# Attention output stages with one reciprocal of compact denominators, and a causal evacuation in two halves

## What was changed

1. In an output stage the denominators are no longer loaded repeated over 16 partitions for each chunk. All of them (32 x 1024 values) are loaded once, compact, as a tile `ou_c` of 128 x 256 (1, 2 or 4 transfers for window, full and causal). VectorE takes one reciprocal of that tile. The result is written to DRAM, `r_scr`, twice over (2, 4 or 4 transfers), and for each chunk read back as `ou_r`, each row of 512 broadcast to 8 partitions: 256 KB for a chunk, as large as the load of the denominators it replaces.
2. ScalarE and GpSimd have no work left in an output stage: no logarithm, exponential or Newton correction. VectorE adds both the second and the third part, and makes z with one multiplication. Its order is first_two(c), add(c - 2), third(c), z(c).
3. On SyncE's queue the compact transfers come first, then the parts of chunk 0, then (behind a wait for the reciprocal) the write back, the parts of chunk 1, and (behind a wait until the write has landed) the broadcast load of chunk 0; from there on parts and broadcast load of each chunk.
4. Causal attention copies its sums in two instructions of 64x512: queries 0 to 511 in the body of step 4, queries 512 to 1023 after step 7. In the first value step of a pair, TensorE waits for the copy of each half just ahead of that half's matmul. ScalarE's wait for a free buffer stands ahead of the first copy.

```diff
@@ geometries
-        g["evacs"] = 3 if mode == "window" else 1
+        g["evacs"] = {"window": 3, "full": 1, "causal": 2}[mode]
@@ attn_pe, value_step
-                elif t == 0:
+                elif t == 0 and g["packed"]:
                     pe.wait_ge(S["oev"], at(g["before"]["oev"] + (l * U + g["slots"] * i + j)))
...
                 for half, c0, c1 in halves:
+                    if t == 0 and g["mode"] == "causal":
+                        pe.wait_ge(S["oev"], at(g["before"]["oev"] + 2 * (l * U + g["slots"] * i + j) - 1 + half))
                     o, columns = sums(half, c0)
@@ attn_act
-                    ins = act.activation(z.rearrange("p (s r) -> p s r", s=8),
-                                         bank[0:Z_ROWS, 6:8, :].rearrange("p a b -> p (a b)").rearrange(
-                                             "p (r s) -> p s r", s=8), ACT.Copy)
+                    half = t // 4
+                    ins = act.activation(z.rearrange("p (s h r) -> p h s r", s=8, h=2)[:, half, :, :],
+                                         bank[0:Z_ROWS, 6 + half, :].rearrange("p (r s) -> p s r", s=8), ACT.Copy)
...
+                    if g["mode"] == "causal" and t == 4:
+                        sums(i, j, 3)
@@ output stages
-        def out_act(act, S, l, parts=True):
...
-        def out_pool(pool, S, l, parts=True):
...
+            def inverse_in(c):
+                b, g = c // 2, c % 2
+                if scramble:
+                    rows = r_scr.rearrange("u e t -> (u e t)").rearrange("(b m n c) -> b m n c", b=B, m=2, c=CH
+                                                                         )[b, g].unsqueeze(1).broadcast_to([2 * H, H, CH])
...
+                sp.dma_start(ou_r[:, c % OR, :], rows).then_inc(S[f"inv{c % OR}"], 16)
+
+            for dst, src in sums:
+                sp.dma_start(dst, src).then_inc(S["sums"], 16)
+            rows_in(0)
+            sp.wait_ge(S["rec"], at(l + 1))
+            for dst, src in back:
+                sp.dma_start(dst, src).then_inc(S["back"], 16)
+            rows_in(1)
+            sp.wait_ge(S["back"], at(2 * l + (2 if not parts else 6 if scramble else 4), 16))
             for c in range(NCH):
+                if c >= 2:
+                    rows_in(c)
+                inverse_in(c)
@@ out_dve
+            v.wait_ge(S["sums"], at(l + (1 if not parts else 2 if project else 5), 16))
+            settled(v)
+            v.reciprocal(ou_c, ou_c).then_inc(S["rec"], 1)
+            for c in range(NCH + 2):
+                if parts and c < NCH:
+                    first_two(c)
+                if c >= 2:
+                    add(c - 2)
+                if parts and c < NCH:
+                    third(c)
                 if c < NCH:
-                    raw(c)
-                if 1 <= c <= NCH:
-                    z(c - 1)
+                    z(c)
```

More of the change, by code:

```diff
@@ L1287, in sums @@
                 act.wait_ge(S["pv"], at(step_no(g, l, i, j, t + 1)))
-                if t == 0 or g["mode"] != "window":
+                if t == 0 or g["mode"] == "full" or (g["mode"] == "causal" and t == 3):
                     act.wait_ge(slot_sem(S, "z", j),
@@ L1458, in build @@
         ou_n2 = take([OR, CH])
-        ou_d = take([OR, CH])
+        ou_r = take([OR, CH])
         ou_z = take([OR, CH])
[L1461 to L1464, removed]
+        ou_c = take([U * T // P])
+        OU_NAMES = ["rec", "n1", "n2", "z", "mm", "x"]
+        OU_DMA = ["sums", "back", "in0", "in1", "in2", "in3", "inv0", "inv1", "inv2", "inv3"]
@@ L1466, in out_in, with out_inverse @@
         def out_in(S, l, c, parts):
             uses = NCH // OR
-            before = 2 * uses * (LAYERS if parts else l) + (4 * uses * (l - LAYERS) if parts else 0)
-            return S[f"in{c % OR}"], at(before + (4 if parts else 2) * (c // OR + 1), 16)
+            before = uses * l + (2 * uses * (l - LAYERS) if parts else 0)
+            return S[f"in{c % OR}"], at(before + (3 if parts else 1) * (c // OR + 1), 16)
+        def out_inverse(S, l, c):
+            return S[f"inv{c % OR}"], at(NCH // OR * l + c // OR + 1, 16)
@@ new lines, in out_sums @@
+        def out_sums(l, scramble, parts):
+            if scramble:
+                sums = scrambled(z_scr[3]).rearrange("(b x y m) s h r -> x y h b (m s) r", x=2, y=2, m=2)
+                back = r_scr.rearrange("u e t -> (u e t)").rearrange("(n e x c) -> e x n c", n=U * 2, e=2, x=2)
+                into = [(ou_c[64 * x:64 * (x + 1), y * P:(y + 1) * P], sums[x, y, 0, :, :, :])
+                        for x in range(2) for y in range(2)]
+                return into, [(back[e, x], ou_c[64 * x:64 * (x + 1), :]) for e in range(2) for x in range(2)]
+            if parts:
+                into = [(ou_c[64 * a:64 * (a + 1), :],
+                         z_packed[4 * a + 3].rearrange("(u d) (q t) -> d u q t", d=HD, q=2)[0, :, :, :]) for a in range(2)]
+                back = r_scr.rearrange("u e (a q t) -> e a u q t", a=2, q=2)
+                return into, [(back[e, a], ou_c[64 * a:64 * (a + 1), :]) for e in range(2) for a in range(2)]
+            else:
+                sums = z_scr[3].rearrange("u d (q t) -> d u q t", q=4)[0, :, :, :]
+                back = r_scr.rearrange("u e (q t) -> e u q t", q=4)
+            return [(ou_c, sums)], [(back[e], ou_c) for e in range(2)]
@@ L1472, in out_sp, with rows_in @@
         def out_sp(sp, S, l, scramble=False, parts=True):
-            for c in range(NCH):
+            sums, back = out_sums(l, scramble, parts)
+            def rows_in(c):
                 b, g, s = c // 2, c % 2, S[f"in{c % OR}"]
@@ L1476, in out_sp @@
                     sp.wait_ge(S["z"], at(l * NCH + c + 1 - OR))
-                for buf, part in ((ou_d, 3), (ou_n, 0), (ou_n1, 1), (ou_n2, 2))[0:4 if parts else 2]:
+                for buf, part in ((ou_n, 0), (ou_n1, 1), (ou_n2, 2))[0:3 if parts else 1]:
                     src = z_scr[part]
@@ new lines, in out_dve, with first_two, third, z @@
+        def out_dve(v, S, l, bias, project=True, parts=True):
+            def first_two(c):
+                n, g = l * NCH + c, c % OR
+                v.wait_ge(*out_in(S, l, c, parts))
+                v.tensor_tensor(ou_n[:, g, :], ou_n[:, g, :], ou_n1[:, g, :], ALU.add).then_inc(S["n1"], 1)
+            def third(c):
+                n, g = l * NCH + c, c % OR
+                v.wait_ge(S["n1"], at(n + 1 - LAYERS * NCH))
+                v.tensor_tensor(ou_n[:, g, :], ou_n[:, g, :], ou_n2[:, g, :], ALU.add).then_inc(S["n2"], 1)
+            def z(c):
@@ L1506, in out_pool @@
                 n, g = l * NCH + c, c % OR
                 if parts:
[L1508 to L1524, removed]
@@ L1525, in raw @@
                     v.wait_ge(S["n2"], at(n + 1 - LAYERS * NCH))
-                v.wait_ge(S["rec"], at(n + 1))
+                else:
+                    v.wait_ge(*out_in(S, l, c, parts))
+                v.wait_ge(*out_inverse(S, l, c))
                 if c >= OR:
                     v.wait_ge(S["mm"], at(n + 1 - OR))
[L1529 to L1535, removed]
+                v.tensor_tensor(ou_z[:, g, :], ou_n[:, g, :], ou_r[:, g, :], ALU.mult).then_inc(S["z"], 1)
@@ L2457, in _ @@
                 phase_end(pool, "attn", l)
-                out_pool(pool, OU, l, parts=False)
                 phase_end(pool, "out", l)
@@ L2604, in _ @@
                 phase_end(act, "attn", l)
-                out_act(act, OU, l, parts=False)
                 phase_end(act, "out", l)
@@ L2617, in _ @@
             phase_end(act, "attn0")
-            out_act(act, OU, LAYERS)
             phase_end(act, "out0")
```

20 lines of the change are left out of this document (5 added, 15 removed).

## The computation

```python
# two layers (l = 0, 1), sliding window of 16 tokens to either side
h = layer_norm(x, ln1_g[l], ln1_b[l])
x = x + sliding_window_attn(h, attention_mask, Wq[l], Wk[l], Wv[l], Wo[l], bo[l])
h = layer_norm(x, ln2_g[l], ln2_b[l])
x = x + (relu(h @ W1[l] + b1[l]) @ W2[l] + b2[l])
...
h = h + L0_attn(_layernorm(h))   # full attention over 1024 keys, projection w_end, residual
h = h + L0_ffn(_layernorm(h))    # 8 experts, top 2
h = h + L1_attn(_layernorm(h))   # causal attention with rope, grouped keys, no projection
h = h + L1_ffn(_layernorm(h))    # 16 experts and a shared one, top 2
```

## Baseline

| | |
|---|---|
| median of 3 runs | 2836.18 us (2834.78 to 2842.52) |
| profiled execution | 2832.74 us, span 2831.0 us |
| TensorE matmul busy | 2036.2 us, 72% of the span |
| VectorE busy | 1859.6 us, 66% |
| ScalarE busy | 1179.6 us, 42% |
| GpSimd busy | 1135.7 us, 40% |
| chain that ended last, by engine | PE 39%, DVE 17%, issue 13%, POOL 9%, DMA 8%, SPq 5%, ACT 4% |

### Its profile

One profiled execution on the slowest core, in us unless ns is written; L12 is line 12 of the kernel. 1 busy time (PEld: TensorE's weight loads), 2 busy tenths in 40 slices (PEclk: granted clock), 3 DMA queues, 4 the chain that ended last, 5 costly groups with the idle time before them and its releaser, 6 DMA issues.

```text
span 2831.0 us, 46256 instructions
## 1 busy us (share of the span) xinstructions
PE 2036.2 (72%) x11644; PEld 1258.3 (44%) x11683; DVE 1859.6 (66%) x3813; ACT 1179.6 (42%) x2256; POOL 1135.7 (40%) x1090
## 2 busy tenths in 40 slices
PE   2659958579877799999995539925599999246762
PEld 1447724357634434444442439922244444035551
DVE  2935562745464599999996714447688888668782
ACT  1324533235534246666664114412255555314551
POOL 5300020300021446666666472445355555537144
PEclk9879979889978689999997569958699999668995
DMA  3555420655411711111113223214322222512332
GB/s 81 201 158 117 90 66 12 248 126 118 99 34 58 257 29 51 41 46 46 41 45 118 100 87 92 85 30 156 108 63 57 56 62 55 130 41 91 103 113 71
DMA packets 225648, 253.56 MB, mean 90 GB/s; under 512 B 29851, under 2 KB 155836, under 8 KB 225019
## 3 DMA queue, kind: packets, MB, share of 16 engines
q1 hardware_dynamic: 216284, 232.95, 28.7%
q0 software_dynamic: 9216, 18.89, 2.5%
HBM read 128.58 MB, written 122.33 MB: 89 GB/s over the span
## 4 chain that ended last, share of the span: by engine, by line
PE 39%; DVE 17%; issue 13%; POOL 9%; DMA 8%; SPq 5%; ACT 4%; DVEq 2%; POOLq 1%; ACTq 1%; PEldq 0%
PE bank L1221 4%; PE bank L1142 4%; PE bank L1214 4%; PE bank L1178 4%; DMA work<-work 4%; SPq L968 3%; PE bank L1198 3%; PE bank L1978 3%; POOL rows_scr L1836 2%; DVE work L469 2%; PE bank L1576 2%; POOL work L661 2%; PE bank L1583 2%; DVE work L1384 2%; POOL work L1845 2%
## 5 line engine op out<-in xcount | busy, mean ns | idle before, releaser
L1283 ACT ACTIVATE work<-bank 128x1024 f32<-128x1024 f32 (+2 forms) x704 | 519.3, 742 | 518.7 <-PE bank L1178 246.5
L1384 DVE TENSOR_REDUCE work<-bank 128x1 f32<-128x512 f32 (+1 forms) x896 | 535.7, 629 | 93.5 <-PE bank L1142 60.5
L939 POOL TENSOR_TENSOR r_work<-work 128x1024 fp32r<-128x1024 f32 (+4 forms) x256 | 387.2, 1513 | 207.6 <-DVE r_work L939 107.2
L1142 PE MATMUL bank<-work 96*128 96x512 bf16 (+1 forms) x896 | 334.2, 377 | 48.6 <-DMA work<-v_scr 44.1
L939 DVE TENSOR_TENSOR r_work<-work 128x1024 fp32r<-128x1024 f32 (+3 forms) x256 | 285.9, 1117 | 20.6 <-ACT work L1283 19.2
L1178 PE MATMUL bank<-work 99*128 99x512 bf16 (+1 forms) x896 | 269.8, 363 | 20.9 <-DMA work<-work 20.3
L1214 PE MATMUL bank<-work 128*128 128x512 bf16 (+3 forms) x857 | 262.6, 371 | 28.7 <-ACT work L1296 22.7
L1381 DVE TENSOR_REDUCE work<-bank 96x4 f32<-96x512 f32 x192 | 131.7, 687 | 151.6 <-PE bank L1137 146.0
L1845 POOL DMA_INDIRECT work<-made_scr,work x128 | 128.0, 1000 | 225.0 <-DMA made_scr<-work 157.6
L1221 PE MATMUL bank<-r_work 128*128 128x512 f32 x512 | 212.1, 495 | 0.4 <-POOL r_work L939 0.4
L661 POOL TENSOR_TENSOR work<-work 128x352 bf16<-128x352 f32 (+2 forms) x80 | 90.6, 1133 | 266.3 <-DVE work L788 266.3
(11 more groups left out here) (265 smaller groups left out, 4336.6 us busy)
## 6 DMA issues: line engine op xcount, KB each, us to landing
z_scr<-work SPq DMA_DIRECT2D x256, 64.0 KB
work<-z_scr SPq DMA_DIRECT2D x64, 256.0 KB, 3.9
work<-k_stack SPq DMA_DIRECT2D x32, 444.0 KB
work<-q_stack SPq DMA_DIRECT2D x32, 432.0 KB
work<-rows_scr SPq DMA_DIRECT2D x108, 128.0 KB, 2.3
made_scr<-work SPq DMA_DIRECT2D x108, 128.0 KB
work<-q_stack SPq DMA_DIRECT2D x64, 192.0 KB
work<-k_stack SPq DMA_DIRECT2D x64, 192.0 KB
```

The source lines that it names most:

```text
L939: eng.tensor_tensor(R["rest"][t % 4][:, lo:T], R["p"][t % 4][:, lo:T], R["high"][t % 4][:, lo:T], ALU.subtract).then_inc(S[name], 1)
L1142: last = pe.matmul(o[:, 0:w], R["q"][0:sr, j, t * P:(t + 1) * P], R["k"][0:sr, j, k0:k0 + w], start=True, stop=True)
L1283: act.activation(o, x, ACT.Exp, scale=SCALE).then_inc(S["exp"], 1)
L1384: ins = v.tensor_reduce(R["mh"][:, j % 4, t, k0 // CH:k0 // CH + 1], o[:, 0:w], AX_X, ALU.max)
```

## Measured

New time over old: 0.9886, so faster.

| kernel | median us | lowest to highest | ratio to before (95%) |
|---|---|---|---|
| before | 2835.48 (4 runs) | 2830.46 to 2842.52 | 1 |
| after | 2806.8 (4 runs) | 2799.4 to 2813.66 | 0.9886 [0.9867, 0.9904] |
| after, built and timed again beside others | 2807.36 | 2802.41 to 2809.33 | 0.988 [0.9858, 0.9901] |

What follows compares the result with a forecast made beforehand. Output stages were taken as paced by GpSimd, causal attention as held at pair borders by TensorE's wait for the copy. Savings of 32 + 20 = 52 us gave 2781 profiled, 2785 median; range 2770 to 2806.

Steps and rivals of the forecast that it cites:

- part 3: Causal attention: copying in two halves saves 0.65 us at each of 31 pair borders, 20 us; bounds 12 to 26.
- 0.2 or less: Causal attention's pair border: TensorE's wait for the copy was to fall to this many us, from 0.82.
- The rival in which VectorE holds the pair: Causal attention: VectorE or exponentials hold it, the border's wait only moves; output stages alone gain, 2802 us; chance 0.16.
- The reciprocal: Head of each output stage: one VectorE reciprocal of 128x256 takes 1.7 us; bounds 0.58 and 2.8.
- VectorE's 0.69: Output stages: with GpSimd silent, VectorE's dependent instructions cost 0.69 us start to start.
- the landing of the writes: Head of each output stage: the write back lands 2.2 us after its last issue; bounds 1.9 and 3.0.
- So I price it as a plain one.: Output stages: the broadcast load taken as fast as a plain load, some 0.9 us, judged by the mask load.
- the pace of the full and causal stages: Behind the head, a chunk takes 2.75 us in the full output stage and 3.4 in the causal one.
- the rival with 0.10: Output stages: slow head chain or DMA pace (writes 3 us, broadcasts 1.4) leaves 12 us saved of 32; 2805; chance 0.10.
- The bound of 3.6 us a chunk in the full stage: Full output stage: DMA pace could be 3.6 us a chunk instead of 2.75, 6 us worse.
- The window stages: Window output stages: 1.9 us a chunk, with 2.08 for TensorE's two matmuls; 4.6 us saved each, twice 9.
- The head chain: Output stages' start: compact load, reciprocal, write back, broadcast load; first z 9.6, 11.4 and 12.4 us after first issue.

Runs made afterwards that it cites:

- evac_only: The kernel before with only the causal copy split in two halves, old output stages kept: 2817.97 us against 2842.54, ratio 0.9922.
- copy_first: The changed kernel with the copy of queries 512 to 1023 ahead of the last step's exponential in causal attention: 2800.56 us, one run.
- plain_loads: The changed kernel with each broadcast load replaced by a load of 128 different 2 KB rows of stored denominators, reciprocals left out of output: 2789.8 us, ratio 0.9826.
- inverse_first: The changed kernel with chunk 0's broadcast load issued ahead of chunk 1's parts: 2820.15 us, one run; full stage 42.4 us, causal 46.4.
- best: The changed kernel with TensorE spreading reciprocals by a 0/1 matrix (no DRAM write or broadcast) and the second causal copy ahead of the exponential: 2758.59 us, ratio 0.9721.
- pe_spread: The changed kernel with TensorE spreading the reciprocals by a 0/1 matrix, no write back or broadcast load: 2768.64 us, ratio 0.9747.

## Afterwards

### Why the prediction was right or wrong

- **The direction and part 3 were right.** 0.65 us of a border's wait was to go, and a pair to take 11.6 us instead of 12.26. The first half's matmul now starts 0.16 us behind the one in front, and pairs of 11.6 us are there, beside others of 11.9. Causal attention gave 15.7 us in the first profile and 16 to 22 over all, against 20. The wait for the copy did not fall to 0.2 or less, as the prediction asked, but to 0.37. The rival in which VectorE holds the pair fell: `evac_only` alone gains 22 us, and `copy_first` takes another 0.24 us off each pair.
- **The reciprocal was right**: 1.75 us, 1.7 forecast from 6.0 ns an element. The Trainium skill's repeat count of 8 ("VectorE: DVE Perf Modes", "Walkthrough: the 8-slice pipeline in each mode") had given an estimate of 2.1, which the measured 1.75 speaks against. VectorE's 0.69 and the landing of the writes (2.1 us, 2.2 forecast) were right also.
- **The step that failed is "So I price it as a plain one."** The broadcast load was priced by the mask's, which reads long rows: its packets are of 16 KB in the trace, one row of that length for each of 128 partitions, 2 MB in 8.4 us. The new loads read rows of 2 KB, eight times each, and are slower for their bytes. (From which length between 4 and 16 KB on the repeats cost nothing was not tried, and that the length is what sets the mask apart is argued, not shown.) `plain_loads` is the sum's own assumption made real, and shows that the pace of the full and causal stages held: 2.71 and 3.38 us a chunk for 2.75 and 3.4, and 3.6 and 4.24 with the broadcast. The broadcast costs 18 us over the stages, nearly all of the 19 that the output stages fell short. It comes nearest to the rival with 0.10 (12 us from the output stages, 2805 in all; 12.8 and 2806.8 came), for its term of the broadcast loads and not for its slow writes. The bound of 3.6 us a chunk in the full stage, too, was reached by this cause.
- **Where the sum came out by luck.** Four stages of plain loads make 124.4 us, and the forecast's 123.5, but by terms that cancel: window stages 2 us shorter each than forecast, the full one 1.4 longer, the causal one 3.9. The window stages had been priced with 2.08 us for two matmuls, TensorE at 1.2 GHz, where later chunks had 1.13 us. In the forecast TensorE was too slow and the broadcast load too fast; together they made 26.5 us, and the first window stage measured 26.7.
- **The head chain was mis-sized**, 1.1, 3.1 and 3.8 us too short in the window, full and causal stages. The prediction had named more than 3 us as a sign that it is wrong, and this sign came in two of the stages. With plain loads 0.9, 2.5 and 3.0 us of it remain, so most of it is not the broadcast. In the full stage the compact loads took 0.3 us more than forecast, the four writes 0.6 (they need 2.50 us to issue, 0.62 each and not 0.44), and the broadcast load, behind chunk 1's three, 2.2: it landed 5.4 us after its issue, where the forecast had 3.1. The effect was small, since chunk 1 then came sooner, and `inverse_first` shows that a shorter head alone buys nothing.
- **The Trainium skill's rule on the outermost dimension** ("DMA: Bandwidth & Descriptors", "Why a DMA increments its semaphore by 16 and not by 1") gave an estimated loss of 1 us for the causal compact loads. They landed, and the reciprocal began, 4.3 us behind the first issue (3.8 forecast); no run here changes that shape alone, so it stays open.
- **The second window stage** was taken to be as long as the first, and differs by up to 2.4 us from it in the profiles of this change; only a row of its own shows that.

### What to carry to other kernels

When a row is used to price a new transfer, match the length of a contiguous row and how often each is read, not only the total size. Where a small value must reach many partitions, and TensorE is idle, try a matmul by a 0/1 matrix in place of a store and a broadcast load: here it took the traffic off the queue and the write's landing off the chain. When a total agrees with a forecast, compare the terms too. And after a change has moved a stage's bound to DMA, count the bytes it reads again before reordering the queue.

### What the hardware showed that was not expected

Broadcast loads of 2 KB rows read 8 or 16 times each made a full or causal output stage 5 to 6 us longer for 8 such loads of 256 KB; with rows read twice the full stage lasted 36.2 us, and 35.9 with plain loads. The plain packets beside such loads were slowed with them.

TensorE's granted clock in the same stage differed between the kernels. The first window output stage ran at 0.52 before, 0.69 after, 0.67 in `plain_loads` and 0.85 in `best`, that is more and more of it at 2.4 instead of 1.2 GHz. Before, its matmuls came in twos with 0.6 us of idleness or more in front of each; in `best` and `pe_spread` the spreading matmuls stand in between with no idleness that the timeline shows, and two projection matmuls took 1.02 us, where two took 2.08 before. A row of `pe_spread`:

```profile
373.97 1.02 PE L1601 MATMUL bank<-work,w_tok 128*128 128x512 f32 x2
```

So the 32 more matmuls of a window stage did not lengthen it: 22.6 us, against 24.4 in `plain_loads`, which has no slow loads and no such matmuls, but still the write back and a wait for it.
